# A deeper lag between scores, transposes and value products, with the side tiles dealt out anew

## The edit

TURN goes from 2 to 3 and WEIGH from 3 to 4: at step s, PE transposes head s-3 and weighs the values of head s-4. The side tiles are put into other steps, with the orders of banks that follow from it, and the drain behind the last batch has one more step on each engine. The number of P buffers (3), of PT buffers (2) and the operations themselves stay.

```diff
     front(0, ("x", 0))
-    tail(0, ("c0", 0))
+    tail(0, ("c0", 0), ("c0", 1))
     front(1, ("k", 0), ("k", 1))
-    tail(1, ("c0", 1))
     front(2, ("k", 2), ("q", 0))
     tail(2, ("c0", 2))
     front(3, ("q", 1), ("q", 2))
-    tail(3, ("r1", 0))
-    front(4, ("a", 0), ("a", 1))
-    tail(4, ("r1", 1), ("r1", 2))
-    front(5, ("a", 2), ("a", 3))
-    tail(5, ("r1", 3), ("c1", 0))
-    front(6, ("b", 0), ("b", 1))
-    tail(6, ("c1", 1))
-    tail(7, ("c1", 2))
-    front(7, ("b", 2))
-    tail(8, ("o", 0))
-    front(8, ("v", 0), ("v", 1))
-    tail(9, ("o", 1))
-    put(9, ("r0", 0))
-    put(10, ("r0", 1), ("r0", 2))
-    front(10, ("v", 2), ("v", 3))
-    put(11, ("r0", 3))
+    tail(4, ("r1", 0))
+    front(4, ("a", 0), ("v", 0))
+    tail(5, ("r1", 1), ("r1", 2))
+    front(5, ("a", 1), ("v", 1))
+    tail(6, ("r1", 3), ("c1", 0))
+    front(6, ("a", 2))
+    tail(7, ("c1", 1))
+    front(7, ("a", 3), ("b", 0))
+    tail(8, ("c1", 2))
+    front(8, ("b", 1))
+    front(9, ("b", 2), ("v", 2))
+    tail(10, ("o", 0))
+    put(10, ("r0", 0))
+    tail(11, ("o", 1))
+    front(11, ("v", 3))
+    put(11, ("r0", 1), ("r0", 2), ("r0", 3))
...
-TURN, WEIGH = 2, 3
+TURN, WEIGH = 3, 4
...
-            for s in (H, H + 1):
+            for s in (H, H + 1, H + 2):
                 behind(last, s, TURN, turn_p)
                 behind(last, s, WEIGH, values)
...
-            behind(last, H + 2, WEIGH, values)
+            behind(last, H + 3, WEIGH, values)
```

More of the change, by code:

```diff
@@ L295, in tiles @@
             if b.i is None and b.k == 0:
-                first, before = FRONT_TILES, [(b, "v", j) for j in range(4)]
+                first, before = FRONT_TILES, [(b, "b", 1), (b, "b", 2), (b, "v", 2), (b, "v", 3)]
             else:
                 first = 2 * FRONT_TILES + OWN_TILES + (b.k - 1) * MERGED
-                before = [(b.after(-1), "r0", 2), (b, "v", 2), (b, "v", 3), (b.after(-1), "r0", 3)]
+                before = [(b, "v", 3)] + [(b.after(-1), "r0", j) for j in (1, 2, 3)]
             return in_order(b, plan(b.exists(-1), b.exists(1)), first, before)
@@ L313, in build @@
                              beside_last[-G_BANKS:])
-        last_c0, last_rel, last_out = last_tail[:3], last_tail[3:8], last_tail[8:]
+        last_c0, last_rel, last_out = last_tail[:3], last_tail[3:9], last_tail[9:]
         def x_bank(b):
@@ L650, in _ @@
             last = Batch(B - 1)
-            behind(last, H, TURN, move_pt)
-            behind(last, H, WEIGH, move_ot)
+            for s in (H, H + 1):
+                behind(last, s, TURN, move_pt)
+                behind(last, s, WEIGH, move_ot)
             std(2)
-            behind(last, H + 1, TURN, move_pt)
-            behind(last, H + 1, WEIGH, move_ot)
+            behind(last, H + 2, TURN, move_pt)
+            behind(last, H + 2, WEIGH, move_ot)
             def high_x(b):
@@ L675, in _ @@
             high_x(Batch(0))
-            behind(last, H + 2, WEIGH, move_ot)
+            behind(last, H + 3, WEIGH, move_ot)
             act.activation(unused[:], eps_sb[:], ACT.Gelu)
@@ L814, in _ @@
             behind(last, H, 1, invert_sums)
-            behind(last, H, TURN, low_pt)
-            behind(last, H, WEIGH, move_wt)
+            for s in (H, H + 1):
+                behind(last, s, TURN, low_pt)
+                behind(last, s, WEIGH, move_wt)
             def results(b):
@@ L840, in _ @@
             norm_block(Batch(0))
-            behind(last, H + 1, TURN, low_pt)
-            behind(last, H + 1, WEIGH, move_wt)
+            behind(last, H + 2, TURN, low_pt)
+            behind(last, H + 2, WEIGH, move_wt)
             low_x(Batch(0))
-            behind(last, H + 2, WEIGH, move_wt)
+            behind(last, H + 3, WEIGH, move_wt)
             for tl in last_c0:
```

## What the kernel has to compute

```python
h = tok_embedding(x)                               # (8, 256, 192)
y = layernorm(h)
q, k, v = split(y @ qkv_w.T)                       # 12 heads of 64
attn = (q @ k.T + q . (tab_kv[iv] + tab_kh[ih])) * 64 ** -0.5
attn = softmax(attn)
o = attn @ v + attn . (tab_vv[iv] + tab_vh[ih])
h = h + o @ proj_w.T + proj_b
h = h + gelu(layernorm(h) @ in_w.T + in_b) @ out_w.T
```

## The kernel as it stood

| what | value |
|---|---|
| device time, median of three | 595.81 us |
| profiled execution: its time, its span | 596.07 us, 594.3 us |
| PE busy | 545.5 us (92%) |
| ACT busy | 384.2 us (65%) |
| DVE busy | 363.4 us (61%) |
| POOL busy | 133.2 us (22%) |
| granted TensorE clock, mean | 0.968 |

### Its profile

One profiled execution on the slowest core, in us unless ns is written; L12 is line 12 of the kernel. 1 busy time (PEld: TensorE's weight loads), 2 busy tenths in 40 slices (PEclk: granted clock), 3 DMA queues, 4 the chain that ended last, 5 costly groups with the idle time before them and its releaser, 6 DMA issues.

```text
span 594.3 us, 11075 instructions
## 1 busy us (share of the span) xinstructions
PE 545.5 (92%) x3776; PEld 502.6 (85%) x3776; DVE 363.4 (61%) x872; ACT 384.2 (65%) x1020; POOL 133.2 (22%) x129
## 2 busy tenths in 40 slices
PE   4975998999989998999899979998999878879997
PEld 4974988898989897989898979898989767779997
DVE  5503336856776676567856765678567998752220
ACT  3452777767686766777767667667776887724341
POOL 5430222221232112222222222222222244100000
PEclk9977998999999998999999989999999999879999
DMA  9852411050105010501050105010500200000001
GB/s 233 219 102 47 84 35 16 2 108 14 15 2 107 16 15 4 107 14 14 1 108 16 15 3 107 14 15 1 107 16 14 93 2 1 1 1 28 14 26 40
DMA packets 27859, 26.34 MB, mean 44 GB/s; under 512 B 6269, under 2 KB 26564, under 8 KB 27588
## 3 DMA queue, kind: packets, MB, share of 16 engines
q1 hardware_dynamic: 27658, 25.53, 19.2%
q10 hardware_dynamic: 144, 0.07, 0.1%
HBM read 8.29 MB, written 2.36 MB: 18 GB/s over the span
## 4 chain that ended last, share of the span: by engine, by line
issue 49%; PE 21%; POOL 13%; DVE 7%; SPq 4%; DMA 3%; ACT 2%; POOLq 0%; DVEq 0%; ACTq 0%
POOL P L443 12%; PE bank L897 6%; PE bank L1063 5%; DVE OT L567 3%; DMA K<-k_pair 2%; PE bank L988 2%; PE bank L910 2%; PE bank L1006 2%; SPq L352 1%; DVE negmax L748 1%; PE bank L920 1%; DMA Q<-k_pair 1%; POOL h_sb L437 1%; PE bank L979 1%; SPq L347 1%
## 5 line engine op out<-in xcount | busy, mean ns | idle before, releaser
L443 POOL TENSOR_TENSOR P<-P,rden 128x512 f32<-128x512 f32 x96 | 100.0, 1042 | 355.2 <-DVE rden L753 355.2
L567 DVE TENSOR_TENSOR OT<-bank,OT 64x225 f32<-64x225 f32 (+2 forms) x224 | 102.4, 457 | 54.8 <-PE bank L944 50.5
L910 PE MATMUL bank<-K,Q 96*128 96x256 f32 x384 | 106.4, 400 | 9.7 <-DMA Q<-k_pair 5.3
L609 ACT ACTIVATE PT_hi<-bank 128x512 fp32r<-128x512 f32 x96 | 57.4, 598 | 76.1 <-PE bank L920 76.0
L600 ACT ACTIVATE P<-bank,negmax 128x256 f32<-128x256 f32 x192 | 88.5, 466 | 16.3 <-DVE negmax L748 15.1
L748 DVE TENSOR_REDUCE negmax<-bank 128x2 f32<-128x512 f32 x96 | 66.2, 690 | 35.4 <-PE bank L910 32.8
L910 PEld LDWEIGHTS bank<-K,Q 96*128 96x128 f32 x384 | 68.7, 196 | 18.4 <-issue 6.4
L617 ACT ACTIVATE WT<-bank 32x256 fp32r<-32x256 f32 x192 | 72.3, 377 | 12.6 <-PE bank L935 2.9
L920 PE MATMUL bank<-ident,P 128*128 128x128 f32 x384 | 60.6, 281 | 10.6 <-POOL P L443 10.6
L920 PEld LDWEIGHTS bank<-ident,P 128*128 128x128 f32 x384 | 47.9, 144 | 25.5 <-POOL P L443 17.2
L134 DVE TENSOR_TENSOR PT_lo<-bank,PT_hi 128x512 fp32r<-128x512 f32 x96 | 64.9, 676 | 5.9 <-ACT PT_hi L609 5.6
(11 more groups left out here) (92 smaller groups left out, 958.5 us busy)
## 6 DMA issues: line engine op xcount, KB each, us to landing
K<-k_pair SPq DMA_DIRECT2D x16, 384.0 KB, 5.6
Q<-q_pair SPq DMA_DIRECT2D x16, 384.0 KB
Q<-k_pair SPq DMA_DIRECT2D x16, 102.0 KB
out<-OT SPq DMA_DIRECT2D x8, 192.0 KB, 1.9
Q<-k_pair SPq DMA_DIRECT2D x16, 90.0 KB
K<-in_val_rel SPq DMA_DIRECT2D x3, 264.0 KB, 6.6
K<-in_qkw SPq DMA_DIRECT2D x2, 384.0 KB, 6.6
K<-in_qkw SPq DMA_DIRECT2D x4, 192.0 KB, 6.5
```

The lines of the kernel that those rows point to most:

```text
L443: pool.tensor_tensor(P[h % 3][:], P[h % 3][:], rden[:, h % 4, :].unsqueeze(2).to_broadcast([128, TC, S]), ALU.mult).then_inc(probs_scaled, 1)
L567: ins = eng.tensor_tensor(dst, src, dst, ALU.add)
L609: act.activation(PT_hi[h % 2][:], pt_bank[:, :].rearrange("p (k q) -> p k q", k=TC), ACT.Copy).then_inc(pt_hi_ready, 1)
L910: ins = mm(score_bank[h % 2][:, t * S:t * S + S], Q[b.par][:, h, t * 128:t * 128 + 128], K[b.par][0:AUG, h, :], start=True, stop=True)
```

## Forecast, written ahead of the run

The prediction took TensorE, busy for 92% of the span, to bound the kernel, so only its short waits could move. It summed 595.8 - 8 + 1.5 to 589.5 us, with a range of 583 to 598 us.

## Measured

New time over old: 1.0209, so slower.

The changed kernel took 607.01 us (median of four runs, 606.28 to 607.58) against 595.64 us before in the same series: ratio 1.0209, 95% interval 1.0179 to 1.0239, so about 2% slower.

The account below looks back on a forecast made before the run.

Parts of the forecast that it names:

- the 8 us of gain: Steady batches and start: one more step of lag, about 5 us, outlasts the transposes' GpSimd waits, so about 8 us go.
- the price of the new deal: Side tiles: x_lo starts later but is better hidden, taken as even; no cost of the deal itself entered the sum.
- The transposes' waits for GpSimd's scaled probabilities (10.6 us) go: Attention steps: TensorE's 13 waits, 10.6 us, fall at short steps such as seam and drain; more lag outlasts any.
- The longer drain costs 1 to 2 us net: Last batch: one more drain step costs about the 2.09 us GpSimd wait it gives back, perhaps 1 to 2 us more.
- At the seams the new deal is even: Between batches: three r0 moves precede the normalisation; the 7.0 us x_lo wait gets another c0 tile but starts later; even.
- its help to the short last step: Step 11: the new deal fills this short step with r0, v and o tiles; no separate size given.
- The wait at the turn of the loop stays: Where the loop turns over: the wait on ACT, 4.5 us in two times, is expected to stay.
- The strongest other way: Seams: VectorE late, hn and x_lo hold TensorE 1.5 us more at seven; with longer drain, 600 us; slower 0.18.
- The sign: Whole kernel: chances 0.73 faster by over 0.2%, 0.09 within 0.2%, 0.18 slower; the rival way said slower, 600 us.

## Review

### Why the prediction was wrong

The forecast was 589.5 us, faster (its own terms, 595.8 - 8 + 1.5, add up to 589.3); the kernel took 607.01 us against 595.64, ratio 1.0209. The main cause of the slowdown is the new deal of the side tiles (the projections, relative keys and values that fill up each step), not the lag: with the deeper lag and the old deal the kernel took 595.47 us (ratio 1.0011, 0.9974 to 1.0048), with the new deal and the old lag 607.69 us (1.0215, 1.0147 to 1.0283), as much as with both. Two steps of the forecast failed: the 8 us of gain, of which nothing is left in the end, and the price of the new deal, which stands in the sum as nothing beyond the drain and is about 12 us (by the ratios, 1.0209 less 1.0011).

- *The transposes' waits for GpSimd's scaled probabilities (10.6 us) go.* Right: none is left. *That gives 8 us, in the steady batches and at the start.* Wrong. With the lag alone they go as well, and the time stays. A transpose that no longer waits for GpSimd waits for PT_lo, the low part that VectorE takes out of the transposes' PSUM bank, since the transposes of one head must leave that one bank before the next: 9.7 us of it with the lag alone, 11.7 us with the full change. Nor did most of the 8 us lie there: batch 0 had 1.7 us and the loop 1.7 us, but the last batch 4.7 us, and that batch waits 4.6 us for PT_lo with the lag alone and takes 38.0 us to its last scores either way. In the trace with the lag alone batch 0 is 4.3 us shorter (50.0 us for 54.3), batches 1 to 7 are 1.8 us longer, the drain 2.8, the rest 0.5. The gain in batch 0 is not less waiting: TensorE's idle time there is 3.0 us for 2.8, while its mean clock is 0.96 for 0.88. With the new deal and the old lag batch 0 takes 49.8 us at 0.96 too, so it is not shown that the lag brings this.
- *The longer drain costs 1 to 2 us net.* Too small: from the last scores to the first feed-forward matmul it went from 13.4 to 18.0 us. The lag makes 2.8 us of that; three moves of r0 tiles (relative values of the same batch) on VectorE ahead of PT_lo make most of the other 1.8 (with them alone in the last step, 1.5).
- *At the seams the new deal is even: the next batch's normalised input hn comes later, but x_lo, the low part of the x tile, is better hidden; nothing else of the deal is in the sum but its help to the short last step.* This is the step that missed most. In sums of waits the seams were nearly even: hn rose from 1.9 to 8.5 us, x_lo fell from 7.0 to 1.7. In a steady batch TensorE is idle for 1.76 us with the full change and 1.47 us with the lag alone, and busy for 57.29 us and 57.02. But the wait at the first seam grew to 2.72 us, and shortly behind it the granted clock was at its lower level, 0.51, for 3.4 us; batch 1 takes 3.5 us more than before. VectorE's order at the seams is not the cure: with the normalisation moved ahead of the r0 moves hn fell to 2.0 us and the kernel took 607.66 us, as TensorE then waited for PT_lo and x_lo behind the same moves. What the sum lacked is the rest of the deal: its front half alone (the next batch's relative keys a and b and values v in their new steps) took 599.56 us, ratio 1.0092.
- *The wait at the turn of the loop stays.* It did not: 3.1 to 3.2 us a turn for 2.2, and over the ten microseconds around the first turn the clock was 0.66 for 0.83. The Trainium skill ("TensorE: Matmul & The Clock Gate", part 1) states that TensorE's clock passes at half rate when the engine has idled and at full rate when it has been busy; the trace agrees, with 1.00 ahead of that pause and 0.50 behind it. Why the pause is longer is open: the trace of the changed kernel names no releaser for it, and with the lag alone one turn has a pause of 3.43 us and the other none, so it does not follow the deal alone. The Trainium skill ("Runtime: NRT & Kernel Launch", instruction fetch mechanics) says that a taken branch can force a fetch of instructions before execution goes on; no run here separates that from other causes.
- *The opening* was left out of the sum. The same deal orders the tiles ahead of batch 0, v before b, so the rows of Q that come from b land later: the first scores start 16.6 us after the first a tile is moved, for 15.1.

The strongest other way was named as VectorE coming late to the seams, 1.5 us at each of seven, and a longer drain, 600 us. The sign and the drain were right; at the seams the waits for hn and x_lo together rose by 1.3 us in all, and the clock, the loop turns, the opening and the order of the matmuls were not in it.

The deal's own 10.8 us (the trace of the full change less that of the lag alone, one execution each) lie so: opening 1.9, batches 0 and 1 together 1.5, batches 2 to 6 4.4, batch 7 0.1, drain 1.8, the rest 1.1. Of the 4.4 about 1.6 lie at the two turns of the loop and 2.8 in steady batches of 59.05 us for 58.5. No single piece tried carries it: the front half of the deal alone cost 1.0092, three r0 tiles in the last step alone 1.0071, both with the deeper lag and against the kernel before. How the rest divides stays open, since the other half alone leaves a step without side tiles and took 620.77 us (1.0446), in good part for a reason of its own.

### What to carry to other kernels

Removing a wait gains only what the next engine in line can follow: before counting it, look for the wait that would end last in its place, here PT_lo behind a single PSUM bank. When work is dealt anew over steps, check each step for every engine and not for the fullest one alone, above all the steps at seams, loop turns, opening and drain. A few tenths of a microsecond of waiting moved about cost little; one pause behind which the clock falls is paid again in the steps that follow.

### What the hardware showed that was not expected

A step that is too short has a price too. In the kernel with the other half of the deal alone (c0, r1, c1, o and r0 tiles moved), step 9 is left without side tiles; TensorE ran through it in 2.0 us, stood 2.01 us, and step 10 then took 7.4 us in two batches and about 9.0 in four. These windows of that kernel begin at two such pauses of the same length, one of a 9.1 us step and one of a 7.4 us step; the granted clock is what tells them apart, so the length of a pause did not alone decide it:

```profile
410.00:419.00 9.00, 8.57 (x50) 8.38 (x51) 5.34 (x13) 5.12 (x16) 2.30 (x3) 0.81 0.01 3
...
283.70:291.00 7.30, 7.28 (x52) 7.12 (x53) 5.25 (x12) 5.12 (x16) 2.28 (x3) 1.00 0.01 3
```

And batch 0 shows the other direction. Before, it ran at a mean clock of 0.88, in the changed kernel at 0.96. Length times clock is 47.8 us before and 46.6 after, so by this estimate 4.6 of the 5.8 us that it is shorter came back by the clock. As the kernel with the new deal and the old lag also ran it at 0.96, in 49.8 us, what raised the clock stays open. The windows of batch 0, before and then after:

```profile
51.60:105.90 54.30, 51.55 (x313) 46.12 (x313) 25.65 (x56) 36.37 (x99) 11.49 (x12) 0.88 0.18 37
```

```profile
53.40:101.90 48.50, 47.15 (x303) 41.29 (x303) 23.06 (x50) 35.27 (x98) 12.14 (x12) 0.96 0.22 42
```
